# Dense rows of the first pass centred by TensorE instead of VectorE, with the bank layout and the order of look-ups changed around it

**Trace summary.** The page is one execution under the profiler, slowest core; times in us unless marked ns, Lnnn a source line. Parts: engine busy times, 40 slices in busy tenths (PEclk is TensorE's granted clock), DMA queues, the critical chain, the costliest instruction groups (busy, mean ns, idle before and its releaser), DMA issues.

```text
span 3065.0 us, 30516 instructions
## 1 busy us (share of the span) xinstructions
PE 1562.0 (51%) x7612; PEld 1141.0 (37%) x7612; DVE 2225.7 (73%) x5854; ACT 1035.2 (34%) x2116; POOL 1893.2 (62%) x1896
## 2 busy tenths in 40 slices
PE   1123333334310888726666545655666656665663
PEld 0022333233200445414455433534444434444442
DVE  6748999999967878935555634668866769766775
ACT  0014444444420333413333233434443434443221
POOL 0057766665278455667777774647775537773776
PEclk9985555565555877957777766668887668886555
DMA  0023433343320111142222211333332333333443
GB/s 7 0 55 88 118 109 101 112 112 99 95 66 7 30 34 37 41 86 65 61 64 60 53 39 32 68 74 102 105 106 55 68 81 103 109 94 91 125 120 82
DMA packets 279784, 226.51 MB, mean 74 GB/s; under 512 B 161732, under 2 KB 209856, under 8 KB 279482
## 3 DMA queue, kind: packets, MB, share of 16 engines
q1 hardware_dynamic: 221113, 184.48, 21.5%
q0 software_dynamic: 58496, 40.08, 6.2%
HBM read 151.81 MB, written 84.50 MB: 77 GB/s over the span
## 4 chain that ended last, share of the span: by engine, by line
POOL 33%; DVE 25%; issue 14%; DVEq 11%; PE 10%; DMA 3%; ACT 2%; SPq 1%; ACTq 0%; POOLq 0%
POOL big L1063 13%; POOL G L1043 12%; POOL out L1070 6%; PE bank L1536 3%; DVE den L1346 2%; DVE den L408 2%; DVE den L406 2%; PE bank L966 2%; DVEq L833 2%; DVEq L385 2%; DVEq L560 2%; DVE big L1673 2%; POOL regs L1939 1%; DVE den L386 1%; DVE XC L561 1%
## 5 line engine op out<-in xcount | busy, mean ns | idle before, releaser
L1063 POOL DMA_INDIRECT big<-layer_rows,late x392 | 399.1, 1018 | 187.7 <-issue 126.4
L1939 POOL DMA_INDIRECT regs<-in_x,G x200 | 202.9, 1015 | 308.1 <-DVEq L1792 174.2
L1536 PE MATMUL bank<-regs,SQ 99*128 99x256 bf16 x1308 | 262.1, 380 | 86.4 <-ACT SQ L1439 81.8
L1948 POOL DMA_INDIRECT regs<-in_x,G x200 | 210.0, 1050 | 121.7 <-DVE G L530 63.2
L674 POOL DMA_INDIRECT x_after_layer<-big,scat_i x200 | 196.5, 982 | 132.6 <-DVE big L850 84.2
L1070 POOL DMA_INDIRECT out<-G,scat_i x196 | 194.7, 994 | 106.4 <-issue 62.1
L1043 POOL DMA_INDIRECT G<-x_after_layer,own_i x196 | 201.0, 1026 | 70.0 <-issue 60.8
L1346 DVE SCALAR_TENSOR_TENSOR den<-steps,late,bank 128x256 f32<-128x256 f32 x436 | 183.3, 477 | 81.3 <-PE bank L1536 81.1
L1043 POOL DMA_INDIRECT G<-x_after_layer,far_i x196 | 196.8, 1004 | 65.3 <-issue 65.3
L1536 PEld LDWEIGHTS bank<-regs,SQ 99*128 99x128 bf16 x1308 | 168.9, 134 | 165.2 <-ACT SQ L1439 104.1
L1031 POOL DMA_INDIRECT late<-degree_factors,late x152 | 152.1, 1000 | 98.4 <-DMA degree_factors<-den 55.2
(11 more groups left out here) (409 smaller groups left out, 5287.6 us busy)
## 6 DMA issues: line engine op xcount, KB each, us to landing
den<-in_x SPq DMA_DIRECT2D x96, 256.0 KB, 4.0
x_after_layer<-den SPq DMA_DIRECT2D x96, 256.0 KB, 2.3
regs<-x_after_layer SPq DMA_DIRECT2D x96, 256.0 KB, 2.8
out<-regs SPq DMA_DIRECT2D x96, 256.0 KB, 2.1
XC<-row_of_far_degree SPq DMA_DIRECT2D x109, 128.0 KB, 3.4
layer_rows<-TS SPq DMA_DIRECT2D x98, 128.0 KB, 1.9
regs<-sought SPq DMA_DIRECT2D x49, 196.0 KB
regs<-row_of_edge SPq DMA_DIRECT2D x75, 128.0 KB
```

What stands on the lines that cost most here:

```text
L1063: ahead(g, l, REVERSED, lambda u, l=l: g.indirect_dma_start(far[:, tile_of(u // C, u % C), :], None, xt_d[l - 1], bass.IndirectOffsetOnAxi ...
L1536: ins = pe.matmul(bank[2 + 2 * b + k // 2][:, (k % 2) * 256:(k % 2) * 256 + 256], OH[b][0:RB1 + 1, k * P:(k + 1) * P], TAB[0:RB1 + 1, part ...
L1939: g.indirect_dma_start(GR[:, c % DEEP, k, 0, :], None, a["x"], bass.IndirectOffsetOnAxis(ap=own0[:, c * C + k:c * C + k + 1], axis=0), bou ...
L1948: g.indirect_dma_start(GR[:, c % DEEP, k, 1, :], None, a["x"], bass.IndirectOffsetOnAxis(ap=far0[:, c * C + k:c * C + k + 1], axis=0), bou ...
```

**Timings so far.**

- time, median of 3 runs: 3068.01 us (3067.27 to 3074.73)
- profiled execution, its own time: 3066.8 us
- its span in the profile: 3065.0 us
- mean granted TensorE clock: 0.704
- VectorE (DVE) busy: 2225.7 us, 73%
- GpSimd (POOL) busy: 1893.2 us, 62%
- TensorE (PE) matmuls, weight loads: 1562.0 us, 1141.0 us
- ScalarE (ACT) busy: 1035.2 us, 34%

**Reference program.**

```python
h = jnp.maximum(_layernorm(x, axis=-1), 0.0)
# layer 0: four heads, two softmaxes over the edges of each receiver
proj  = jnp.einsum('nf,hfg->nhg', h, w_proj)
delta = proj[src] - proj[dst]
radial_logits = einsum('ehf,hf->eh', delta, radial_score) - scale * edge_weight[:, None]
tangential_logits = einsum('ehf,hf->eh', delta, tangential_score)
out = seg_softmax_msg(radial_logits) + seg_softmax_msg(tangential_logits)   # segment sums over dst
x = x + h + out.mean(axis=1) @ w_out
# layer 1: three passes over the same edges
h = jnp.maximum(_layernorm(x, axis=-1), 0.0)
y, total = h, h
for l in range(3):
    mask = clip(sigmoid(att(relu(y[src] @ nb_W[l] + nb_b[l]), relu(y[dst] @ self_W[l] + self_b[l]))) * 1.5 - 0.45, 0, 1)
    d = clip((segment_sum(mask, src) + 1e-6) ** -0.5, 0, 10)
    y = segment_sum((mask * d[src] * d[dst])[:, None] * y[dst], src)
    total = total + y
return x + total
```

**Patch.** Before, VectorE centred each dense chunk of the first pass by a reduction and a subtraction. After, TensorE turns the chunk (four transposes of 128x128 into bank 2 or 7), ScalarE copies that to SBUF, and TensorE multiplies it by a centring matrix CM (identity minus 1/64 in each block of 64) into bank 3 or 6; ScalarE squares it and VectorE scales it from there. All this runs one step ahead. The look-ups of layer 0 keep one pair of banks (4 and 5) instead of two, the first of them waits for both tables, and the scores lie behind the turned pairs in banks 0 and 1. VectorE's and TensorE's order in the loop changes, the dense chunks have a ring of six buffers instead of five. In the sum stage the turned rows use two banks instead of three, the weights lie in one bank, the wait for the output projection moves from the weighing to the renewal of the rows, and TensorE's look-up comes two steps later. In layer 1 the look-ups of the degree factors are made two look-ups ahead of their use. Some semaphores are merged under new names.

```diff
@@ -62,7 +62,7 @@
 DCH = 96
-DEPTH = 5
+DEPTH = 6
 RUN_IDS = [[*range(DCH + 2)], [*range(49)], [*range(49, DCH + 2)]]
...
@@ -203,6 +203,8 @@
         MB = [regs[0:F, k * 256:(k + 1) * 256].bitcast(BF16) for k in range(4)]
+        XT = [regs[:, o:o + 512] for o in (10544, 11528)]
+        CM = regs[:, 11400:11528]
         GH = [den[0:F, 2048 + k * 512:2560 + k * 512] for k in range(2)]
...
@@ -380,54 +379,65 @@
             v.wait_ge(signal(f"da_in{c % DEPTH}"), run_need(tag, c))
-            ins = v.tensor_reduce(run_sum(tag, c)[0:n], X_[0:n], AX.X, ALU.add)
-            if not by_row(tag, c):
-                v.drain()
-                ins = v.scalar_tensor_tensor(C_[0:n], bc(run_sum(tag, c)[0:n], F), -1.0 / F, X_[0:n], ALU.mult, ALU.add)
-            ins.then_inc(signal(f"{name}_cen"), 1)
+            v.tensor_reduce(run_sum(c)[0:n], X_[0:n], AX.X, ALU.add)
+            v.drain()
+            v.scalar_tensor_tensor(C_[0:n], bc(run_sum(c)[0:n], F), -1.0 / F, X_[0:n], ALU.mult, ALU.add).then_inc(signal("dn_cen"), 1)
...
             v.wait_ge(signal(f"{name}_sq"), i + 1)
-            if by_row(tag, c):
-                v.reciprocal(st[0:n, 2], st[0:n, 2])
-                v.drain()
-                ins = v.scalar_tensor_tensor(st[0:n, 1], st[0:n, 0], -1.0 / F, st[0:n, 2], ALU.mult, ALU.mult)
-            else:
-                ins = v.tensor_reduce(st[0:n, 1], Q_[0:n], AX.X, ALU.add)
-            ins.then_inc(signal(f"{name}_var"), 1)
+            v.tensor_reduce(st[0:n, 1], Q_[0:n], AX.X, ALU.add).then_inc(signal(f"{name}_var"), 1)
...
             v.wait_ge(signal(f"{name}_std"), i + 1)
-            if not by_row(tag, c):
-                v.reciprocal(run_scale(tag, c)[0:n], st[0:n, 2])
-                v.drain()
+            v.reciprocal(run_scale(tag, c)[0:n], st[0:n, 2])
+            v.drain()
+            if tag is RUN_A:
+                v.scalar_tensor_tensor(C_[0:n], centred(c)[0:n], 0.0, bc(st[0:n, 2], F), ALU.max, ALU.mult).then_inc(signal("dn_free"), 1)
+            else:
                 v.scalar_tensor_tensor(C_[0:n], C_[0:n], 0.0, bc(run_scale(tag, c)[0:n], F), ALU.max, ALU.mult)
-                v.drain()
+            v.drain()
             v.tensor_tensor(X_[0:n], X_[0:n], C_[0:n], ALU.add).then_inc(signal(f"{name}_done"), 1)
...
             n, (X_, C_, Q_, st), (name, i) = run_parts(tag, c), run_buf(tag, c), lane(tag, c)
-            s_.wait_ge(signal(f"{name}_cen"), i + 1)
-            if by_row(tag, c):
-                for r in range(RW):
-                    s_.activation(Q_[0:n, r], X_[0:n, r], ACT.Square, bias=st[0:n, 0, r:r + 1], scale=-float(F), accum_out=st[0:n, 1, r:r + 1])
-                s_.drain()
-                ins = s_.activation(st[0:n, 2], st[0:n, 1], ACT.Sqrt, bias=eps_c[0:n, :], scale=1.0 / F ** 3)
+            if tag is RUN_A:
+                s_.wait_ge(signal("dn_cen"), c + 1)
+                s_.activation(Q_[0:n], centred(c)[0:n], ACT.Square).then_inc(signal(f"{name}_sq"), 1)
             else:
-                ins = s_.activation(Q_[0:n], C_[0:n], ACT.Square)
-            ins.then_inc(signal(f"{name}_sq"), 1)
+                s_.wait_ge(signal("dn_cen"), len(RUN_A[1]) + i - NCH + 1)
+                s_.activation(Q_[0:n], C_[0:n], ACT.Square).then_inc(signal(f"{name}_sq"), 1)
...
             s_.wait_ge(signal(f"{name}_var"), i + 1)
-            if by_row(tag, c):
-                for r in range(RW):
-                    ins = s_.activation(C_[0:n, r], X_[0:n, r], ACT.Relu, bias=st[0:n, 1, r:r + 1], scale=st[0:n, 2, r:r + 1])
-            else:
-                ins = s_.activation(st[0:n, 2], st[0:n, 1], ACT.Sqrt, bias=eps_c[0:n, :], scale=1.0 / F)
-            ins.then_inc(signal(f"{name}_std"), 1)
+            s_.activation(st[0:n, 2], st[0:n, 1], ACT.Sqrt, bias=eps_c[0:n, :], scale=1.0 / F).then_inc(signal(f"{name}_std"), 1)
+        def centred(d):
+            return bank[(3, 6)[d % 2]][:, :].rearrange("p (r f) -> p r f", f=F)
+        def dense_turn(pe, d):
+            pe.wait_ge(signal(f"da_in{d % DEPTH}"), run_need(RUN_A, d))
+            if d >= 2:
+                pe.wait_ge(signal("dn_ev"), d - 1)
+            for q in range(4):
+                ins = pe.transpose(bank[(2, 7)[d % 2]][:, q * P:(q + 1) * P], run_rows(RUN_A, d)[:, 2 * q:2 * q + 2, :].rearrange("p r f -> p (r f)"), ident[:, :])
+            ins.then_inc(signal("dn_tp"), 1)
+        def dense_evict(s_, d):
+            s_.wait_ge(signal("dn_tp"), d + 1)
+            if d >= 2:
+                s_.wait_ge(signal("dn_cen"), d - 1)
+            s_.activation(XT[d % 2], bank[(2, 7)[d % 2]][:, :], ACT.Copy).then_inc(signal("dn_ev"), 1)
+        def dense_centre(pe, d):
+            pe.wait_ge(signal("dn_ev"), d + 1)
+            if d >= 2:
+                pe.wait_ge(signal("dn_free"), d - 1)
+            for q in range(4):
+                ins = pe.matmul(bank[(3, 6)[d % 2]][:, q * P:(q + 1) * P], XT[d % 2][:, q * P:(q + 1) * P], CM, start=True, stop=True)
+            ins.then_inc(signal("dn_cen"), 1)
@@ -508,10 +518,10 @@
                 pe.wait_ge(signal("look_hot"), e + 1)
-                if e >= 2:
-                    pe.wait_ge(signal("look_sel"), e - 1)
+                if e:
+                    pe.wait_ge(signal("look_sel"), e)
                 for k in range(C):
-                    o_ = bank[4 + 2 * b + k // 2][:, (k % 2) * 2 * COLS:(k % 2 + 1) * 2 * COLS]
+                    o_ = bank[4 + k // 2][:, (k % 2) * 2 * COLS:(k % 2 + 1) * 2 * COLS]
                     for h in range(2):
@@ -522,7 +532,7 @@
                 v.wait_ge(signal("look_mm"), e + 1)
-                row = lambda k, o: bank[4 + 2 * b + k // 2][:, (2 * (k % 2) + o) * COLS:(2 * (k % 2) + o + 1) * COLS]
+                row = lambda k, o: bank[4 + k // 2][:, (2 * (k % 2) + o) * COLS:(2 * (k % 2) + o + 1) * COLS]
                 for k in range(C):
...
@@ -734,31 +745,27 @@
                 b = c % 2
+                d0, d1 = dense_of_step(c)
+                look_dve(v, c + AHEAD)
+                run_second(v, RUN_A, d0)
+                if d1:
+                    run_second(v, RUN_A, d1)
                 v.wait_ge(signal(f"ring{c % RING}"), own_need(c))
...
                 rows = GR[:, c % DEEP]
-                d0, d1 = dense_of_step(c)
-                before = dense_of_step(c - 1)[1] if c else None
                 norm_first(v, "g", b, rows.rearrange("p c d f -> p (c d) f"))
-                if before:
-                    run_second(v, RUN_A, before)
-                run_first(v, RUN_A, d0)
+                run_third(v, RUN_A, d0)
                 norm_second(v, "g", c, b)
-                run_second(v, RUN_A, d0)
+                if d1:
+                    run_third(v, RUN_A, d1)
+                if c:
+                    scored(c - 1)
                 norm_third(v, "g", c, b)
...
                 v.tensor_tensor(big2[:, tiles(c), :], rows[:, :, 0, :], XC[:, b, :, 0, :], ALU.add).then_inc(signal("g_own"), 1)
-                run_third(v, RUN_A, d0)
-                look_dve(v, c + AHEAD)
-                if c:
-                    scored(c - 1)
-                if before:
-                    run_third(v, RUN_A, before)
-                if d1:
-                    run_first(v, RUN_A, d1)
             scored(NCH - 1)
@@ -814,17 +821,14 @@
             def weigh(c, b, j):
-                if c >= 5:
-                    v.wait_ge(signal("n_proj"), c - 4)
-                if c in (0, 1, 2 * WHELD, 2 * WHELD + 1):
-                    lo = c // 2
-                    n = min(WHELD, NCH // 2 - lo)
-                    v.tensor_copy(WUP[c % 2][:, 0:n, :], BTc[:, lo:lo + n, c % 2, :])
+                if c % WHELD == 0:
+                    n = min(WHELD, NCH - c)
+                    v.tensor_copy(WUP[:, 0:n, :], BTc[:, c:c + n, :])
                     v.drain()
                 if not early(c):
-                    v.wait_ge(signal("m_tp"), 2 * (c - 1))
+                    v.wait_ge(signal("dn_tp"), len(RUN_A[1]) + 2 * (c - 1))
                 v.tensor_tensor(Zs[b], big1[:, tiles(c), :].unsqueeze(2).broadcast_to([P, C, HEADS, F]),
-                                bc(WUP[c % 2][:, c // 2 % WHELD, :].rearrange("p (t h) -> p t h", h=HEADS), F), ALU.mult).then_inc(signal("m_z"), 1)
+                                bc(WUP[:, c % WHELD, :].rearrange("p (t h) -> p t h", h=HEADS), F), ALU.mult).then_inc(signal("m_z"), 1)
             def scan(c):
@@ -845,8 +849,7 @@
             def renew(c):
-                if c + 5 >= NCH:
-                    v.wait_ge(signal("n_proj"), c + 1)
+                v.wait_ge(signal("n_proj"), c + 1)
                 v.tensor_tensor(big2[:, tiles(c), :], bank[6 + c % 2][:, 0:C * F].rearrange("p (c f) -> p c f", f=F), big2[:, tiles(c), :], ALU.add).then_inc(signal("n_rows"), 1)
@@ -867,28 +870,35 @@
             s_.wait_ge(signal("scores_c"), 2)
-            for e in range(AHEAD + 1):
+            for e in range(AHEAD + 2):
                 look_act(s_, e)
-            for c in range(NCH):
```

(147 more changed lines are left out.)

15 lines of the change are left out of this document (4 added, 11 removed).

**Predicted.** VectorE was taken to bound layer 0's loop, with GpSimd's gathers the second bound once centring left. 3068 - 103 (loop, net of look-ups ahead) - 15 (sum stage) - 25 (layer 1) = 2925 us, range 2870 to 2985 us.

**Outcome.** New time over old: 0.9229, so faster.

The changed kernel takes 2830.92 us, median of 4 runs (2829.05 to 2836.97), against 3067.64 us for the kernel before in the same rounds: ratio 0.9229, 95% interval 0.9207 to 0.9252, 236.7 us less. Its profiled execution has a span of 2829.6 us and a mean granted TensorE clock of 0.768. The forecast was 2925 us.

What follows compares the result with a forecast made beforehand.

Steps and rivals of the forecast that it cites:

- Layer 1's look-ups: Layer 1: ordering look-ups two ahead returns a third of VectorE's 81.3 us wait for look-up matmuls, -25 us.
- The sum stage: Sum stage: the weighing's 33.6 us wait for the output projection moves behind the scan; TensorE and VectorE close behind, -15 us.
- The look-ups ahead of the loop: Ahead of layer 0's loop: look-ups on one pair of banks, held until the second table is ready, cost about 12 us.
- The loop: Layer 0's loop: without centring on VectorE, 11.0 us a step instead of 13.3, GpSimd the second bound; 115 us less.
- The way to the other side: Layer 0's loop: TensorE's low clock adds 7.2 us, its round trip holds steps at 14 us; about 3115 us, slower 0.05.

**Why the prediction was wrong, and what it had right.**

The main cause of the 236.7 us is that VectorE no longer centres the dense chunks in layer 0's loop: 10.70 us a step instead of 13.20, 122.6 us over 49 intervals. The kernel before with the centring left out, and nothing put in its place, took 2956.5 us instead of 3068.6. The next is layer 1's look-ups ordered two ahead: 70.5 us in the first two passes. The sum stage gives 34.2 and the stretch behind the loop 11.0 us. The forecast was 2925 us with 2870 as its low end; 94 us were missing. It had right that VectorE's centring was what held the loop up and that GpSimd would set the pace without it. What failed were the sizes of the terms, all to the same side: about 45.5 us at layer 1's look-ups, 19.2 in the sum stage, 12 ahead of layer 0's loop, 11.0 behind it and 8 in it.

1. **Layer 1's look-ups, forecast 25, measured 70.5 us: the step that failed most.** The forecast took VectorE's wait of 81.3 us in front of the selections, and let only a third come back (25 us), because the last of three passes runs at the pace of GpSimd's scatters. But by pass the wait was 38.9 us in the first, 38.4 in the second and 3.9 in the last: it stood almost wholly where it counts. With the look-ahead alone in the kernel before, the time was 2996.2 us instead of 3068.6, and pass 1 took 113.1 instead of 147.9 us. The cause: a step whose factors GpSimd brings occupies VectorE for 1.3 us, the next look-up TensorE for 2.8 us (1.6 us where its clock is high), and the list let TensorE start it only one step ahead. Counting ahead in look-ups, two of them, instead of in steps mends that. With one look-up ahead instead of two the changed kernel took 3014.3 us instead of 2835.0.

2. **The sum stage, forecast 15, measured 34.2 us.** The forecast named the wait of 33.6 us at the weighing and expected half of it to turn up elsewhere. None did: banks and wait alone gave 37 us (3031.3 us), the later look-up alone 32 us (3036.3 us), both together 3035.9 us. They are two cuts of one round trip between TensorE and VectorE. The measured size has a share of chance in it. The unchanged stage took 339.4 us in the profiled execution of the kernel before and 315.7 us in that of the kernel with the look-ahead alone; held against the second, the changed kernel's 305.2 us would be a gain of 10.5 us. The forecast counted nothing for the look-up's place in TensorE's list, which by itself would have been worth as much.

3. **The look-ups ahead of the loop, forecast 12 us of cost, measured none.** The first norm step starts at 231.7 us instead of 232.0: GpSimd's first gathers take until then in either kernel. The delay on TensorE did come: VectorE's selections from the first look-ups waited 17.0 us for it instead of 1.4 us. But it is hidden behind the gathers. A cost was put into the sum without asking what else has to end at that point.

4. **The stretch behind the loop, not in the sum, 11.0 us.** The last dense chunk is normed earlier within the last step. In the chain of waits before, its addition and its store:

```profile
888.23 0.70 DVE den L408
889.24 10.79 DMA x_after_layer<-den
```

and after:

```profile
758.50 0.70 DVE den L401
759.22 6.46 DMA x_after_layer<-den
```

The addition starts 9.2 us behind the last norm reduction (879.0) before and 2.4 us after (756.1), and the store itself takes 6.5 us instead of 10.8. All the loads of the softmax wait for that store. Without the centring but in the old order and with the old ring of five buffers that stretch stayed at 64.2 us. So it is not the missing centring but the order, as the start of the addition shows; the store's share was not tested by itself.

5. **The loop, forecast 11.0 us a step, measured 10.70: right in kind, 8 us short in size.** The balance of VectorE (10.4 us left) against GpSimd's eight gathers (10.4 to 10.6 us) held. The kernel before with the centring simply left out ran at 10.79 us a step. That GpSimd is now the bound is seen in two numbers: ahead of its gathers it waited for another engine for 5.0 us in all from 250 to 760 us, and 1.5 us less of VectorE per step shortened the step by 0.33 us.

6. **The way to the other side did not come.** It had TensorE at its low clock with 7.2 us more of work in each step, a step of 14 us and 3115 us in all (a price that leaves out the 40 us which the other two stages were forecast to give). The new matmuls and turns took 4.2 us a step (201.7 us from 250 to 760 us). In the windows view, 300 to 600 us (busy us and counts of PE, PEld, DVE, ACT and POOL, then the granted clock, DMA share and GB/s), before and after:

```profile
300.00:600.00 300.00, 114.95 (x666) 92.81 (x666) 278.49 (x832) 133.83 (x270) 196.47 (x191) 0.55 0.39 108
```

```profile
300.00:600.00 300.00, 207.56 (x1475) 189.03 (x1474) 269.77 (x901) 188.98 (x385) 233.26 (x220) 0.80 0.46 133
```

The granted clock went from 0.55 to 0.80 with TensorE's busy time from 38% to 69%. That is the new TensorE work and not the shorter step: with the centring left out and nothing new on TensorE the clock was 0.59 in this stretch. Nor did the loop need the higher clock, since at 0.59 it ran at 10.79 us a step.

**What to carry to other kernels.**

Split a wait by stage before discounting it: one row of 81 us was the sum of two passes where nearly every microsecond counted (77 us of wait, 70.5 us gained) and one with 4 us. Where steps alternate between costly and cheap ones, count an engine's lead in units of the costly work, not in steps; here two look-ups ahead were needed and one was not enough. When two waits lie on one round trip, removing either can give nearly all of it, and the sum of both is bounded by the next engine's pace (here 1.28 us for each indirect DMA of GpSimd). A cost that ends where something else is waited for anyway, as the 12 us ahead of the loop, is worth nothing until that other end moves.

**What the hardware showed that was not expected.**

More TensorE work raised its granted clock so far (0.55 to 0.80, look-up matmuls 355 to 307 ns in the mean) that 2.2 times as many matmuls (1475 for 666 in 300 us) did not hold the loop up. Without the added work the same loop, just as short, had a clock of 0.59.

An indirect DMA on GpSimd costs it 1.0 us in the median and a gap of 0.30 us, for gathers and scatters alike. The far gathers of layer 0's loop are longer in the mean, and by different amounts (1105 ns in the changed kernel, 1049 ns without its last addition). That is not VectorE's load as such: in the kernel before they took 1049 ns with VectorE busy for 93% of the time from 300 to 600 us, and 1105 ns after with 90%. In one kernel, that without the centring, it is plainly the gathers that ran beside VectorE's addition (1369 ns against 999 ns).

Behind a copy of 128x96 values that takes 0.26 us, with a drain, GpSimd was idle for 9.6 us; put elsewhere, a gap of 8.7 us went along. Where no copy stood at that second place the gap was 1.9 us. Whether copy or drain makes it was not tested.

The kernel before spread over 39 us (3042.9 to 3081.6 in 19 runs). With the sum stage's banks and wait changed it spread over 6 us (3030.1 to 3036.0 in 10 runs), with the later look-up alone over 15 us (3028.8 to 3044.3 in 10 runs), and the changed kernel over 8 us (4 runs). The traces show one place where it comes from: the same sum stage took 339.4 us with a granted clock of 0.80 in one execution and 315.7 us with 0.89 in another. Its round trip runs through TensorE. Whether the clock makes the stage short or the short stage raises the clock is not shown.
